# Expert products of a decoder layer: second products issued two at a time, with a ring of 18 GELU outputs

**Trace summary.** One profiled execution on the slowest core, in us unless ns is written; L12 is line 12 of the kernel. 1 busy time (PEld: TensorE's weight loads), 2 busy tenths in 40 slices (PEclk: granted clock), 3 DMA queues, 4 the chain that ended last, 5 costly groups with the idle time before them and its releaser, 6 DMA issues. The chain is left out here.

```text
span 1267.5 us, 20579 instructions
## 1 busy us (share of the span) xinstructions
PE 1106.9 (87%) x7001; PEld 603.3 (48%) x7001; DVE 805.2 (64%) x1600; ACT 666.1 (53%) x748; POOL 240.4 (19%) x176
## 2 busy tenths in 40 slices
PE   5858999999969999997289999897558999999997
PEld 4713333333323333325279999787443344343433
DVE  7679988877857787805855666456892443444443
ACT  3504456665645566684423333222216887878784
POOL 0090000000000000004340000031902444434443
PEclk9959999999979999999689999978757999999998
DMA  4674201500430000003110000000545555545562
GB/s 129 178 98 64 38 2 28 75 1 2 64 41 1 2 2 2 1 1 123 56 43 1 0 0 0 2 9 20 136 116 122 119 119 114 121 116 130 114 136 50
DMA packets 36036, 75.27 MB, mean 59 GB/s; under 512 B 7950, under 2 KB 24462, under 8 KB 31758
## 3 DMA queue, kind: packets, MB, share of 16 engines
q1 hardware_dynamic: 35520, 74.03, 26.7%
q0 software_dynamic: 432, 0.10, 0.1%
HBM read 58.28 MB, written 9.44 MB: 53 GB/s over the span
## 5 line engine op out<-in xcount | busy, mean ns | idle before, releaser
L653 DVE TENSOR_REDUCE att_pmax<-att_banks 128x1 f32<-128x512 f32 (+3 forms) x640 | 352.2, 604 | 69.4 <-PE att_banks L531 40.5
L633 ACT ACTIVATE att_prob<-att_banks 128x1024 f32<-128x1024 f32 (+3 forms) x320 | 276.0, 895 | 225.8 <-PE att_banks L574 121.3
L1601 ACT ACTIVATE ffn_hid<-ffn_banks 128x1536 f32<-128x1536 f32 x171 | 239.6, 1449 | 55.4 <-PE ffn_banks L1554 55.4
L531 PE MATMUL att_banks<-att_kst,att_qst 96*128 (+4 forms) x640 | 214.6, 364 | 46.1 <-DMA att_kst<-scratch_qk_parts 18.9
L1615 DVE SCALAR_TENSOR_TENSOR keep_v<-ffn_banks,keep_b,keep_attn 128x512 f32<-128x512 f32 x128 | 96.1, 751 | 177.6 <-PE ffn_banks L1562 177.6
L570 PE MATMUL att_banks<-att_qst,att_kst 99*128 (+4 forms) x640 | 178.7, 352 | 2.0 <-DMA att_qst<-att_nrow 0.7
L1545 POOL TENSOR_TENSOR keep_v<-keep_v 128x512 f32<-128x512 f32 x96 | 123.3, 1284 | 214.3 <-DVE keep_v L1615 214.2
L531 PEld LDWEIGHTS att_banks<-att_kst,att_qst 96*128 96x128 bf16 (+1 forms) x640 | 61.0, 98 | 204.6 <-issue 102.2
L1554 PE MATMUL ffn_banks<-keep_stack,keep_w 98*128 98x512 f32 x512 | 154.9, 425 | 3.5 <-PEq L106 3.3
L585 PE MATMUL att_banks<-att_prob,att_vg 128*32 128x512 f32 (+3 forms) x1280 | 148.4, 540 | 4.9 <-ACT att_osb L642 4.9
L1554 PEld LDWEIGHTS ffn_banks<-keep_stack,keep_w 98*128 98x128 f32 x512 | 87.9, 192 | 113.0 <-ACT ffn_hid L1601 60.1
(11 more groups left out here) (229 smaller groups left out, 1604.8 us busy)
## 6 DMA issues: line engine op xcount, KB each, us to landing
keep_attn<-scratch_gates SPq DMA_DIRECT2D x128, 256.0 KB, 4.5
scratch_qk_parts<-qkv_parts SPq DMA_DIRECT2D x32, 192.0 KB, 3.1
att_kst<-scratch_qk_parts SPq DMA_DIRECT2D x18, 256.0 KB, 15.2
keep_stack<-route_th SPq DMA_DIRECT2D x32, 128.0 KB, 2.3
att_qst<-scratch_qk_parts SPq DMA_DIRECT2D x3, 768.0 KB, 9.5
qkv_x<-in_x SPq DMA_DIRECT2D x4, 512.0 KB, 6.6
keep_x<-in_x SPq DMA_DIRECT2D x4, 512.0 KB, 6.8
keep_stack<-route_tl SPq DMA_DIRECT2D x16, 128.0 KB, 2.4
```

The costliest lines, as they stand in the source:

```text
L531: last = pe.matmul(out, qst[0:KROWS, at(query(r, h, qb * P), P)], kst[0:KROWS, at(query(r, h, c * CH), width)], start=True, stop=not diagonal)
L633: act.activation(prob[:, s % 3, heads, off:CH], banks[:, 2 * pair:2 * pair + 2, off:CH], ACT.Exp, scale=SCALE).then_inc(exp_done, 1)
L653: return dve.tensor_reduce(pmax[:, n, c:c + 1], banks[:, bank, 0:width], AX.X, ALU.max)
L1601: act.activation(hid[:, first:first + len(own), :], banks[:, A + UB * (j % 2):A + UB * (j % 2) + len(own), :], ACT.Gelu).then_inc(gelu_don ...
```

**Old kernel.**

| what | before |
|---|---|
| median of 3 runs | 1272.34 us |
| lowest to highest | 1271.03 to 1275.82 us |
| the profiled execution: its own time | 1269.32 us |
| the profiled execution: its span | 1267.5 us |
| PE busy in the span | 1106.9 us (87%) |
| ACT busy in the span | 666.1 us (53%) |
| DVE busy in the span | 805.2 us (64%) |
| 1100 to 1140 us: PE, ACT, DVE, POOL busy | 40.00, 31.49, 17.21, 15.51 us |
| 1100 to 1140 us: granted clock of TensorE | 1.00 |

**Task.**

```python
h = x @ Wm + bm
t = h.reshape(bs * L_ * H, HD)                       # 2048 tokens x 8 heads, 32 wide
w = softmax(t @ expert_emb)                          # 16 experts
topw, topi = top_k(w, 2)
hmid = gelu(einsum('td,edi->tei', t, W1) + b1)       # 128 wide, exact GELU
eo = einsum('tei,eio->teo', hmid, W2) + b2           # 32 wide
comb = (take(eo, topi) * topw[:, :, None]).sum(1)
out = comb.reshape(bs, L_, d) @ Wo + bo
```

**Change tried.** A second is given only when the next one is ready too, and both are laid down one after the other. The order becomes pair, first, first, pair, first, first, first, pair, first, first, first, and so on: three pairs to eight firsts. A combine follows the second pair after the eight seconds that it sums up. An out no longer follows a second: it stands behind the first "first" after a pair. The ring of GELU outputs has 18 slots in place of 12. The matmuls, the GELUs, the two buffers of three banks and the two banks of the seconds stay as they are.

```diff
     for j in range(blocks + 3):
-        while given < halves and ready_block(given) <= j - 3:
-            order.append(("second", given))
-            given += 1
-            if outs:
-                order.append(outs.pop(0))
-            if given >= 8 * (combined + 1) + 3:
+        while given < halves and ready_block(given + 1) <= j - 3:
+            order += [("second", given), ("second", given + 1)]
+            given += 2
+            if given >= 8 * (combined + 1) + 4:
                 order.append(("combine", combined))
                 combined += 1
                 if combined % 4 == 0:
                     outs = [None] + [("out", b) for b in range(combined - 4, combined)]
-            order = [item for item in order if item]
         if j < blocks:
             order.append(("first", j))
+        if outs and order[-2][0] != "first":
+            item = outs.pop(0)
+            order += [item] if item else []
...
-    HU = 12
+    HU = 18
```

**Effect.** Slower: a run takes 2.0% more time than it did.

| what | before | after |
|---|---|---|
| median | 1271.83 us (4 runs) | 1297.66 us (4 runs) |
| lowest to highest | 1271.03 to 1275.82 us | 1296.76 to 1298.67 us |
| ratio, 95% interval | | 1.0197, 1.0181 to 1.0214 |
| the profiled execution's span | 1267.5 us | 1295.9 us |
| PE busy in the span | 1106.9 us | 1109.9 us |

The change made the kernel about 26 us slower, 2%. TensorE's busy time hardly moved; in the stage of the experts it now has idle time, which it didn't have. One row of the table of stretches before the change and two after it show this; the columns are stretch, its length, busy time and instructions of PE, PEld, DVE, ACT and POOL, the granted clock, the DMA share and GB/s.

The account below looks back on a forecast made before the run. The prediction took TensorE's order to set the pace before, and late GELUs holding the two buffers of the firsts to stall it after. It summed 1272 + 33 - 6 = 1299 us, range 1283 to 1314 us.

Parts of the forecast that it names:

- TensorE paces the order of before at 12.72 us for 24 units: In the stage of the experts before the change, TensorE's order sets the pace and GELUs just keep up: 12.72 us.
- a pair takes 1.90 us: Two seconds in a row: the earlier one hands over after 0.88 us in place of 1.00, so about 1.90 us.
- TensorE alone would need about 11.8 us for 24 units in the new order: New order if nothing else waited: 11.8 us for 24 units; kernel 1253 us; chance of faster by over 0.5% 0.08.
- the third first waits for the GELU, and pair and three firsts take 5.39 us: Run of three firsts behind a pair: the third starts at about 4.50 us instead of 3.28, the next pair at 5.39.
- pair and two firsts take 3.48 us: Run of two firsts behind a pair in the new order: 1.90 + 1.58 = 3.48 us.
- the stall costs 33 us in all, net of the saved switches: New order: 14.26 us for 24 units, 1.54 us more; over 21.3 such groups 33 us more.
- the outs (blocks of the output projection, 0.71 us each) give back 6 us by falling into the stall: Of the twelve outs inside the order, two in three would fall into the new stall, giving 6 us back.
- the ring of 18 buys nothing by itself: Larger ring of GELU outputs: gains nothing by itself, as it doesn't free the banks.

**Why the prediction was right.**

In this part a first is three matmuls into one of two PSUM buffers, which one GELU of ScalarE then reads; a second is the product that takes GELU outputs, and a pair is two seconds without a first between them. 24 units are eight firsts and six seconds.

The main cause of the loss is the late GELU. During the 1.86 us of a pair ScalarE runs out of work. Its next GELU starts only 1.00 us after the first behind the pair has begun, takes 1.45 us, and holds the banks that the third first of a run wants, so that this first comes 1.12 us late. That happens twice in 24 units and costs 2.24 us, while three saved switches give 1.02 us back: 1.2 us for 24 units, 26 us for the 512. In the same order the time fell with the length of the GELU: 1.45 us gave 1297.66 us, GELUs over half of the columns (0.81 us) gave 1274.29 us, and GELUs over 32 of the 512 columns (0.25 us) gave 1256.22 us. The order of before stayed within 0.1% of its own time with the same GELUs of 0.81 and of 0.25 us (ratios 1.001 and 1.000).

- **That TensorE paces the order of before at 12.72 us for 24 units: right.** It was busy for 40.00 of 40 us, and shorter GELUs left the time as it was.
- **That a pair takes 1.90 us: right, 1.86 measured.** The 0.88 us of a second followed by a combine stood in for two seconds; a second followed by a second takes 0.86.
- **That TensorE alone would need about 11.8 us for 24 units in the new order: right.** With GELUs of 0.25 us it takes 2 x 4.13 + 3.44 = 11.70 us. The saved switches are real, 12.72 - 11.70 = 1.02 us for three of them, 0.34 us each.
- **That the third first waits for the GELU, and pair and three firsts take 5.39 us: right, 5.25 measured.** The way from the pair's start to the third first was put at 4.50 us and is 4.35: 0.04 us for the pair, and 0.1 us because a first follows the end of a GELU by 0.04 to 0.05 us and not by 0.15.
- **That pair and two firsts take 3.48 us: right, 3.43 measured.**
- **That the stall costs 33 us in all, net of the saved switches: mis-sized, 26 us.** The small excesses of the two figures above add up: 24 units take 13.93 us and not 14.26, and 13.93 - 12.72 = 1.21 us for 24 units makes 26 us.
- **That the outs (blocks of the output projection, 0.71 us each) give back 6 us by falling into the stall: mis-sized, about 4 us.** After the first behind a pair comes an out, and the next out behind the next first, so up to three stand in one run of firsts, while the stall of a run can take in only its 1.12 us. Pair and three firsts took 6.29 us with three outs (at 1056 us), 5.57 with two (at 1142 us) and 5.26 with one (at 1223 us), in place of 5.25. Of the twelve outs, three stood behind firsts in runs of two, where they cost their full price. All together that gives back an estimated 4 us.
- **That the ring of 18 buys nothing by itself: right.** Alone, in the order of before, it gave a ratio of 0.9985 (0.9955 to 1.0015). The new order with the ring of 12 was not run, and by the program 84 of its 171 GELUs would then wait for a slot.
- **That TensorE's clock stays: not said but taken for granted, and right.** The granted clock was 1.00 in each stretch from 980 to 1260 us.

Two small costs were not in the sum. A combine (the sum over the experts) now follows the second of a pair and waits until VectorE has read the first of the pair out of the same bank; at 1112 us it starts 1.94 us after the pair, 1.08 us after the second of it, and not 0.88, in all an estimated 15 x 0.2 = 3 us. The row of that wait, after the change, in the view of waits from 940 to 1290 us, with total, times and longest:

```profile
PEld ffn_banks L1571 <- DVE keep_v L1615: 13.9, 15, 0.9
```

These are times of the weight load, much of them beneath matmuls of the pair that still ran; the combine itself came only 0.2 us later. The other cost is at the start of the stage. The first pair comes 7.9 us after the first first, behind five firsts, where the first second came after 6.1 us, behind four. The fifth first is work that is only done earlier (0.69 us), so about 1 us of it is lost.

The sum by the measured pieces is 26 + 3 + 1 - 4 = 26 us, and from the first first to the last second the stage took 322.8 us in place of 296.9, 26 us more. The spans of the two profiled executions differ by 28.4 us; the rest, 2.4 us, lies before the stage, where the change does nothing. So the forecast of 1299 us came as close as it did partly by luck, because errors met: a stall taken 7 us too long stood against outs that gave back 2 us less and 4 us of costs that were left out.

The Trainium skill, "TensorEngine Tiling (Array Packing)", section "PSUM Bottleneck", says that tiling speeds up TensorE but not the emptying of PSUM, which may become the bottleneck. No tiling was added here, but the emptying of PSUM became the limit in another way: ScalarE was not overloaded (30.05 of 40 us busy after the change, 31.49 before), but its work arrived in lumps.

**What to carry to other kernels.**

Before work of one kind is grouped to save switches, lay the producer and the consumer of each buffer on one time line. A saved switch (0.34 us here) is worth nothing where the longer absence lets the consumer run dry and what comes behind wants a buffer that the late consumer still holds: here a run of three met two buffers and cost 1.12 us twice in 24 units. Shorter runs are not safe by themselves. With pair, two firsts, single second, two firsts, no run of three is left in the steady order, and the kernel still took 1279.25 us against 1272.29: the second first behind the single came late, as the two GELUs after the pair had both begun late. The test for a run of three on two buffers is short: they are free in time if the way to the consumer's start plus its duration is below the time until the producer comes back to that buffer (1.00 + 1.45 against 1.38 us). A look at the size of the ring belongs to the same plan. To tell such a stall from a slow product, shorten the consumer in steps, and work out beforehand at what length the stall ends: half the GELU's length was still too long, and that run alone would have looked like a refutation.

**What the runs showed of the hardware.**

A GELU from PSUM into SBUF on 128 partitions, float32, took 1.45 us with 1536 elements for each partition, 0.81 us with 768 and 0.25 us with 96. The three lie on a straight line of 0.83 us for 1000 elements and a fixed part of 0.17 us. The Trainium skill, "ScalarE: Activation LUTs", section "Rules for kernel authors", gives a budget of about 0.83 ns for an element and about 0.3 us for each instruction with its bias as a pointer operand. The slope agrees; these GELUs are called without a bias, and their fixed part was 0.17 us.

At a granted clock of 1.00, a float32 product of four 32-column blocks followed another after 0.86 us (the pair's 1.86 less 1.00), and a first followed it after 1.00 us; the first's weight load sat idle for 0.84 us before it. The way back, first to product, cost 0.89 us where first to first cost 0.69. The two differences, 0.14 and 0.20 us, are the 0.34 us of a switch.
